# Taking the per-gather wait out of GpSimd's gather loop in a routed-experts stage

## The chip, the cores and the metric

One NeuronCore of a Trainium2 chip runs the whole kernel. The metric is the device time of one execution, in microseconds (us); lower is better. Times of the profile are counted from the first instruction.

## The reference

The model takes x of shape (16, 32, 32, 128) in fp32, 16384 tokens of width 128, through three layers: a windowed attention with an MLP, a landmark (Nystrom) attention with a pseudo-inverse, and a mixture of experts. Only the last matters here:

```python
hs = gelu(einsum('td,nfd->ntf', t, sw1) + sb1)          # 2 shared experts
shared = einsum('ntf,ndf->td', hs, sw2) + sb2.sum(0)
probs = softmax(t @ gate_w.T + gate_b)                   # 8 routed experts
top_v, top_i = top_k(probs, 2)
routed = ...                                             # the 2 chosen experts' outputs,
                                                         # weighted by top_v, per token
out = t + shared + routed
```

Each routed and shared expert is 128 -> 512 -> 128 with a GELU between.

## The kernel before

The kernel is written engine by engine: each engine has its own program, and the programs meet only at semaphores. Its phases follow one another: set-up, window attention, MLP, landmarks, pseudo-inverse, a "mix" phase, and the expert phase `phase_experts`, which begins about 3050 us into the span.

The mix phase, among much else, sends each token's row by an indirect DMA (a scatter of 128 rows, L1737, issued by GpSimd) to a place in DRAM (`xs`) that belongs to its expert; 16 scatters belong to each of the 16 images.

The expert phase works through 540 **chunks**. A chunk is one quarter (128 of the 512 hidden units) of one expert on 512 tokens:

- TensorE multiplies three fp16 products into a PSUM bank (`hidden`, L2356 to L2358) and signals `h_ps`.
- ScalarE reads the bank through GELU into `e_g` (L2204, fp32) and, in some chunks, a second time into `e_ghi` (L2209, fp16).
- VectorE makes `e_ghi` where ScalarE did not (L2300), then `e_glo`, the rest of the fp32 value in fp16 (L2302), and signals `lo_ok`, one count for each chunk.
- TensorE multiplies both halves by the second weight (`output`, L2375 to L2379; 12 matmuls) and signals `y_ps`. TensorE's order is `hidden(c + 2)`, then `output(c)`, so it runs two chunks ahead and no further.

The first 284 chunks (NRC) are the **routed** ones: 71 slots of 512 rows. Each slot's result goes to DRAM as `ys`. The last 256 chunks are the **shared** experts, 8 chunks for each of 32 half images; the 8 chunks of one half image are called a **turn** q here. In turn q, chunks 2 to 5 also carry VectorE's sums of the turn before: two `routed_sum` instructions (L2289) each, which add a gathered row of the routed result, weighted, to `e_acc`.

The gathered rows come from GpSimd's own program. For turn q it issues 8 indirect DMAs (L2188), each of 128 rows of 512 bytes, out of `ys` into one of two buffers `got`:

- ahead of the first turn it waits for all stores of `ys` (`y_out`);
- from q = 2 on it waits until the sums of turn q - 2 are done (`sum_ok`), since they read the buffer that it is about to fill; that is the case at chunk 5 of turn q - 1;
- ahead of each gather it waits for a count of `lo_ok`: gather number 2t + k of turn q is held until VectorE has finished 2t + k chunks of turn q.

VectorE waits for all 8 gathers of turn q (`got_in`) at chunk 2 of turn q + 1. SyncE's program loads `e_acc` and stores the result; it is not touched.

Of the kernel before, what the change touches and what calls it, by code (L numbers as in the profile page):

```python
# [41 lines left out]
FC = F // P  # L42
# [53 lines left out]
def build(nc, NB, A, out):  # L96

    _, _, _, KY, KX = window_constants()
    with ExitStack() as ctx:
# [5 lines left out]
        def sem(name):  # L105
            phase_sems.append(nc.alloc_semaphore(name))
            return phase_sems[-1]
# [1947 lines left out]
        def phase_experts(lnT, posA, wts):  # L2055

            NRC = NR * FC
            NQ = 2 * NB
            NC = NRC + NQ * 2 * FC
            with ExitStack() as c1:  # L2060
# [35 lines left out]
                h_ps, g_ok, hi_a, hi_v, lo_ok, y_ps = (sem("e_" + k) for k in "h_ps g_ok hi_a hi_v lo_ok y_ps".split())  # L2096
# [30 lines left out]
                with nc.Block() as block:  # L2127
# [47 lines left out]
                    @block.gpsimd  # L2175
                    def _(gp):
                        gp.memset(zero[:], 0.0).then_inc(zero_ok, 1)
                        gp.wait_ge(idx_ok, NE)
                        for k in range(2):
                            gp.wait_ge(y_out[k], 16 * ((NR - k + 1) // 2))  # L2180
                        for q in range(NQ):
                            if q >= 2:
                                gp.wait_ge(sum_ok, SUMS * (q - 1))
                            for t in range(4):
                                for k in range(2):
                                    i = k * NP + 4 * (q % 2) + t
                                    gp.wait_ge(lo_ok, NRC + 2 * FC * q + 2 * t + k)
                                    gp.indirect_dma_start(  # L2188
                                        out=got[:, q % 2, k, t, :], out_offset=None, in_=ys,
                                        in_offset=bass.IndirectOffsetOnAxis(idx[:, q // 2, i:i + 1], 0))\  # L2190
                                        .then_inc(got_in[q % 2], 16)
# [297 lines left out]
```

## Time and profile before

| | us |
|---|---|
| median of 3 runs | 3908.0 (3907.3 to 3926.5) |
| the profiled execution, its own time | 3907.3 |
| its span, first to last instruction | 3905.5 |
| TensorE busy | 3235.1 (83%) |
| VectorE busy | 2413.6 (62%) |
| ScalarE busy | 1589.2 (41%) |
| GpSimd busy | 1141.7 (29%) |

The shares are averages over phases that have different limits, so they don't say what sets the end of the expert phase. The views that do are the busy time by stretches, the waits of one engine, and the instructions of one engine in order of time. In these PE is TensorE, PEld its weight loads, DVE VectorE, ACT ScalarE, POOL GpSimd. PEclk is the TensorE clock that was granted, as a share of full speed. Ends of matmuls are modelled, which means that the record shows when TensorE took up a matmul, and a consumer that waits on its semaphore shows when it was really through.

### The profile page before, as it was taken

The page shows a single profiled execution, that of the slowest core. Times are in us where ns is not written, and L with a number is a line of the kernel's source. Part 1 is how long each engine was busy: PE and PEld are TensorE (multiplying, and loading weights), DVE is VectorE, ACT ScalarE, POOL GpSimd, SP SyncE. Part 2 cuts the span into 40 slices and gives each one's busy share as a digit, 9 for nine tenths or more (in the row PEclk, how much of TensorE's full clock was granted, in tenths as well). Part 3 has the DMA queues.
Part 4 walks back from the last instruction along what each step waited for, and adds up shares of the span by engine and source line. Part 5 has one row for each costly group of instructions (what it writes and reads, how often), then busy time and mean ns, then how long its engine had stood idle before and what let it go on. Part 6 is the DMA issues. An engine that isn't in the chain of part 4 may idle for free. (4 is left out here: it accounts for less than half of the span.)

```text
span 3905.5 us, 96986 instructions
## 1 busy us (share of the span) xinstructions
PE 3235.1 (83%) x35431; PEld 2362.5 (60%) x35431; DVE 2413.6 (62%) x6510; ACT 1589.2 (41%) x3175; POOL 1141.7 (29%) x1360
## 2 busy tenths in 40 slices
PE   2888888888886997999888888887884799988887
PEld 1565565656554775777787655665663466655555
DVE  2555555555554555888687776666664577766666
ACT  1444444444443442343300332332331577766665
POOL 0222222222222331111000155554556000035555
PEclk9656555565555998999998987777775899999999
DMA  2000000000000221000000011111111344432222
GB/s 85 15 17 16 16 17 16 17 16 17 17 16 21 68 73 39 22 21 21 6 4 4 26 44 39 43 40 37 42 33 46 94 95 98 94 84 76 78 77 72
DMA packets 298397, 162.23 MB, mean 42 GB/s; under 512 B 98300, under 2 KB 289160, under 8 KB 297736
## 3 DMA queue, kind: packets, MB, share of 16 engines
q1 hardware_dynamic: 281608, 123.16, 11.7%
q0 software_dynamic: 16384, 33.59, 2.9%
q8 instruction: 264, 4.33, 0.5%
q14 instruction: 141, 1.16, 0.1%
HBM read 66.74 MB, written 71.30 MB: 35 GB/s over the span
## 5 line engine op out<-in xcount | busy, mean ns | idle before, releaser
L2302 DVE TENSOR_TENSOR e_glo<-e_g,e_ghi 128x512 f16<-128x512 f32 x540 | 373.5, 692 | 250.2 <-ACT e_ghi L2209 201.1
L2204 ACT ACTIVATE e_g<-psum,b 128x512 f32<-128x512 f32 x540 | 370.3, 689 | 285.9 <-PE psum L2358 236.3
L2375 PE MATMUL psum<-w2hi,e_ghi 128*128 (+1 forms) x2160 | 399.1, 221 | 72.6 <-DVE e_glo L2302 62.8
L2188 POOL DMA_INDIRECT e_got<-ys_dram,e_idx x256 | 252.0, 984 | 609.2 <-DMA ys_dram<-e_yo 421.4
L2379 PE MATMUL psum<-w2hi,e_glo 128*128 (+1 forms) x2160 | 394.3, 220 | 6.9 <-issue 6.8
L2377 PE MATMUL psum<-w2lo,e_ghi 128*128 (+1 forms) x2160 | 393.9, 220 | 0.2
L2375 PEld LDWEIGHTS psum<-w2hi,e_ghi 128*128 128x128 f16 x2160 | 211.9, 98 | 211.4 <-issue 98.9
L592 DVE TENSOR_TENSOR pT<-pT,rpbx 128x512 f32<-128x512 f32 x128 | 90.0, 703 | 356.3 <-ACT pT L544 356.3
L1737 POOL DMA_INDIRECT xs_dram<-m_xt,m_idxl x256 | 262.9, 1027 | 114.4 <-issue 72.3
L479 POOL TENSOR_TENSOR rstd<-mv,eps 128x1 f32<-128x1 f32 x128 | 24.5, 191 | 824.8 <-DVE mv L637 824.8
L586 DVE TENSOR_REDUCE mx<-psum 128x16 f16<-128x1024 f32 x128 | 156.1, 1219 | 126.3 <-PE psum L663 126.1
L2377 PEld LDWEIGHTS psum<-w2lo,e_ghi 128*128 128x128 f16 x2160 | 212.5, 98 | 31.2 <-issue 1.9
L2209 ACT ACTIVATE e_ghi<-psum,b 128x512 f16<-128x512 f32 x334 | 228.5, 684 | 0.0
L696 PE MATMUL psum<-vd,pT 128*64 128x18 f32 x4096 | 225.4, 263 | 0.0
L696 PEld LDWEIGHTS psum<-vd,pT 128*64 128x64 f32 x4096 | 211.2, 209 | 13.2
L2379 PEld LDWEIGHTS psum<-w2hi,e_glo 128*128 128x128 f16 x2160 | 212.6, 98 | 3.0 <-issue 2.9
L2023 PEld LDWEIGHTS psum<-m_zd,m_p1T 128*128 128x128 f32 x1024 | 150.1, 225 | 79.2 <-issue 50.2
L544 ACT ACTIVATE pT<-psum 128x512 f32<-128x512 f32 x256 | 140.0, 605 | 118.2 <-PE psum L680 118.1
L1972 PE MATMUL psum<-m_klm,m_qT 128*128 128x512 f32 x256 | 187.1, 824 | 0.0
L2023 PE MATMUL psum<-m_zd,m_p1T 128*128 128x34 f32 x1024 | 157.7, 305 | 34.4 <-issue 18.9
L1753 ACT ACTIVATE m_p1T<-psum 128x512 f32<-128x512 f32 x128 | 76.4, 597 | 232.9 <-PE psum L1964 168.2
L492 POOL TENSOR_TENSOR pT<-pT,rpbx 128x512 f32<-128x512 f32 x128 | 162.2, 1267 | 22.1 <-ACT pT L544 22.1
(332 smaller groups left out, 8018.8 us busy)
## 6 DMA issues: line engine op xcount, KB each, us to landing
ys_dram<-e_yo SPq DMA_DIRECT2D x71, 256.0 KB
f_xm<-x_dram SPq DMA_DIRECT2D x32, 256.0 KB
mid_dram<-f_xm SPq DMA_DIRECT2D x32, 256.0 KB
l_t<-mid_dram SPq DMA_DIRECT2D x16, 512.0 KB
m_t<-mid_dram SPq DMA_DIRECT2D x16, 512.0 KB
res_dram<-m_rest SPq DMA_DIRECT2D x16, 512.0 KB
e_acc<-res_dram SPq DMA_DIRECT2D x32, 256.0 KB
out_dram<-e_acc SPq DMA_DIRECT2D x32, 256.0 KB
```

What stands on the lines that cost most here:

```text
L492: gp.tensor_tensor(p, p, e, ALU.mult).then_inc(pe_ok.sem, 1)
L696: i = pe.matmul(bank(7)[half(w), 2 * (HD + 1) * h:2 * (HD + 1) * (h + 1)], pT[:, q.odd, j, w, N * g:N * g + N], vd[:, q.u, 2 * q.odd + w, ...
L1737: gp.indirect_dma_start(out=xs, out_offset=bass.IndirectOffsetOnAxis(idxl[w.odd][:, k, t:t + 1], 0), in_=xt16[w.odd][:, t].rearrange("p h ...
L1972: pe.matmul(bank(2 + q.r), qT[q.odd][:, q.t * P:(q.t + 1) * P], klm[q.odd][:].rearrange("p h l -> p (h l)"), start=True, stop=True)\
L2023: i = pe.matmul(bank(6)[:, n * h:n * h + n], p1T[:, j.r, h, :], zd[j.odd][:, h].rearrange("p a d -> p (a d)"), start=True, stop=True)
L2188: gp.indirect_dma_start(out=got[:, q % 2, k, t, :], out_offset=None, in_=ys, in_offset=bass.IndirectOffsetOnAxis(idx[:, q // 2, i:i + 1], 0))\
L2204: ac.activation(g32[:, c % 4, :], bank(c % 4), ACT.Gelu, bias=bias, scale=1.0 / WSCALE)\
L2209: ac.activation(ghi[:, c % 4, :], bank(c % 4), ACT.Gelu, bias=bias, scale=1.0 / WSCALE)\
L2302: ve.tensor_tensor(glo[:, c % 4, :], g32[:, c % 4, :], ghi[:, c % 4, :], ALU.subtract)\
L2375: pe.matmul(o, ghi[:, c % 4, g], w2hi[:, e, f, :], start=first and t == 0, stop=False, skip_group_check=True)
L2377: pe.matmul(o, ghi[:, c % 4, g], w2lo[:, e, f, :], start=False, stop=False, skip_group_check=True)
L2379: i = pe.matmul(o, glo[:, c % 4, g], w2hi[:, e, f, :], start=False, stop=True, skip_group_check=True)
```

## The change

One line goes: GpSimd no longer waits for `lo_ok` ahead of each gather. The wait for `y_out` ahead of all gathers and the wait for `sum_ok` ahead of each turn from q = 2 on stay. Nothing else differs; the computation is the same.

```diff
                         for q in range(NQ):
                             if q >= 2:
                                 gp.wait_ge(sum_ok, SUMS * (q - 1))
                             for t in range(4):
                                 for k in range(2):
                                     i = k * NP + 4 * (q % 2) + t
-                                    gp.wait_ge(lo_ok, NRC + 2 * FC * q + 2 * t + k)
                                     gp.indirect_dma_start(
```

## Rows read from the trace of the kernel before

**Rows 1.** The page: busy time of each engine, and TensorE's clock in 40 slices.
```profile
PE 3235.1 (83%) x35431; PEld 2362.5 (60%) x35431; DVE 2413.6 (62%) x6510; ACT 1589.2 (41%) x3175; POOL 1141.7 (29%) x1360
...
PEclk9656555565555998999998987777775899999999
```

**Rows 2.** Busy time by stretch: routed chunks, shared chunks (us, then each engine, PEclk, DMA, GB/s).
```profile
3054.00:3452.00 398.00, 392.11 (x4250) 269.74 (x4249) 291.47 (x511) 279.14 (x429) 0.00 (x0) 1.00 0.41 94
3452.00:3896.00 444.00, 366.48 (x3818) 241.97 (x3817) 289.72 (x598) 276.70 (x447) 250.15 (x255) 0.97 0.27 76
```

**Rows 3.** Line L2188, the gathers: durations, starts, and what GpSimd waited for before them.
```profile
L2188 POOL DMA_INDIRECT e_got<-ys_dram,e_idx x256: 950/957/1446, 3458.4 to 3897.2; - x128
...
  DVE e_glo L2302: 125.2, 110
```

**Rows 4.** Waits of ScalarE, routed chunks, 3054 to 3452 us (sum, times, longest).
```profile
ACT e_g L2204 <- PE psum L2358: 109.9, 149, 1.2
```

**Rows 5.** Waits of ScalarE, shared chunks, 3458 to 3896 us.
```profile
ACT e_g L2204 <- PE psum L2358: 125.5, 114, 3.0
ACT e_g L2204 <- DMA x_dram<-x: 28.2, 9, 4.5
ACT e_g L2204 <- issue: 10.4, 12, 3.0
```

**Rows 6.** GpSimd in order of time, 3649 to 3664.5 us (start, us, instruction, idle before).
```profile
3651.20 0.96 POOL L2188 DMA_INDIRECT e_got<-ys_dram,e_idx  x1 [2.22 <-DVE e_glo L2302]
...
3658.84 0.96 POOL L2188 DMA_INDIRECT e_got<-ys_dram,e_idx  x1 [0.30 <-issue]
3663.96 0.95 POOL L2188 DMA_INDIRECT e_got<-ys_dram,e_idx  x1 [4.16 <-DVE e_glo L2302]
```

**Rows 7.** TensorE in order of time, 3656.3 to 3657 us.
```profile
3656.47 0.38 PE L2358 MATMUL psum<-lnT,w1lo 128*128 128x512 f16 x1
```

**Rows 8.** ScalarE in order of time, 3650 to 3663 us.
```profile
3655.56 0.69 ACT L2204 ACTIVATE e_g<-psum,b 128x512 f32<-128x512 f32 x1 [1.48 <-PE psum L2358]
...
3661.33 1.27 ACT L2204 ACTIVATE e_g<-psum,b 128x512 f32<-128x512 f32 x2 [4.50 <-DMA x_dram<-x]
```

**Rows 9.** GpSimd in order of time, 3636 to 3647 us.
```profile
3636.31 0.95 POOL L2188 DMA_INDIRECT e_got<-ys_dram,e_idx  x1 [1.67 <-DVE e_glo L2302]
...
3646.19 1.19 POOL L2188 DMA_INDIRECT e_got<-ys_dram,e_idx  x1 [1.35 <-DVE e_glo L2302]
```

**Rows 10.** Busy time by stretch: single turns (13, 14, 28), and 29 turns together.
```profile
3635.30:3647.30 12.00, 9.91 (x105) 6.34 (x105) 9.17 (x19) 8.65 (x14) 6.85 (x7) 1.00 0.30 84
3647.30:3663.30 16.00, 12.23 (x122) 7.77 (x122) 9.18 (x19) 8.99 (x15) 7.81 (x9) 0.90 0.32 87
...
3842.50:3858.40 15.90, 12.15 (x122) 7.69 (x121) 9.14 (x19) 8.96 (x15) 7.69 (x8) 0.89 0.32 88
...
3484.10:3885.30 401.20, 332.79 (x3464) 219.94 (x3465) 266.00 (x551) 251.70 (x406) 226.57 (x231) 0.97 0.27 77
```

**Rows 11.** GpSimd in order of time, the scatters of the mix phase, 2681 to 2691 us.
```profile
2680.97 1.01 POOL L1737 DMA_INDIRECT xs_dram<-m_xt,m_idxl  x1 [0.15 <-issue]
...
2687.35 0.96 POOL L1737 DMA_INDIRECT xs_dram<-m_xt,m_idxl  x1 [0.30 <-issue]
```

**Rows 12.** ScalarE in order of time, mix phase, 2681 to 2691 us.
```profile
2681.81 0.67 ACT L1763 ACTIVATE m_e<-m_e 128x512 f32<-128x512 f32 x1
2688.13 0.60 ACT L1753 ACTIVATE m_p1T<-psum 128x512 f32<-128x512 f32 x1 [5.65 <-PE psum L1964]
```

**Rows 13.** ScalarE in order of time, 3460 to 3478 us.
```profile
3460.57 0.69 ACT L2204 ACTIVATE e_g<-psum,b 128x512 f32<-128x512 f32 x1
...
3476.00 0.69 ACT L2204 ACTIVATE e_g<-psum,b 128x512 f32<-128x512 f32 x1 [0.88 <-PE psum L2358]
```

**Rows 14.** The chain of work that ended last, 3893 us to the end.
```profile
3897.21 2.52 DMA e_got<-ys_dram,e_idx
...
3899.75 0.36 DVE e_acc L2289
```

## The prediction

> **What bounds the kernel now.** I read the page first, only to place the change: GpSimd is busy 29% of the span and TensorE 83% [rows 1], but the line that goes acts in the last 450 us alone. So the second view is the busy time by stretch [rows 2]. The 284 routed chunks take 398 us, 1.40 us each, with TensorE busy 392.1 us: there TensorE sets the pace. The shared chunks, the same work for TensorE, run from 3452 us; 29 whole turns (2 to 30) take 401.2 us [rows 10], which is 13.83 us a turn or 1.73 a chunk. By the routed pace a turn would be 8 x 1.40 = 11.2 us. So 2.6 us are lost in each turn, and neither VectorE (266.0 of 401.2 us) nor ScalarE (251.7) is full. What differs in the shared chunks is VectorE's sums, and the gathers of GpSimd.
>
> Third, who waits. In the routed chunks ScalarE never waits more than 1.2 us for TensorE's product [rows 4]; in the shared chunks it waits up to 3.0, and 9 times up to 4.5 us "for a DMA" that has nothing to do with it [rows 5]. Such a label means that the profile found no due releaser. So I went to the instructions in order of time. In turn 14 GpSimd issues 7 gathers back to back from 3651.20 to 3658.84, one each 1.27 us [rows 6]. TensorE took up the last matmul of a `hidden` at 3656.47 [rows 7], which should end at 3656.85; ScalarE, idle, starts on that product only at 3661.33, after 4.50 us of waiting [rows 8]. That is 1.5 us after the last gather of the run left GpSimd (3658.84 + 0.96 = 3659.80). In turn 13 there are also 7 gathers, but over 9.88 us with pauses [rows 9], and the turn takes 12.0 us; turn 14 takes 16.0 and turn 28, of the same kind, 15.9 [rows 10]. The same shows where nothing waits for `lo_ok`: in the mix phase, over a run of 6 scatters each 1.28 us apart [rows 11], ScalarE sits idle 5.65 us for a product of TensorE [rows 12]. My reading: TensorE's results are signalled late while indirect DMAs follow each other closely, and hardly at all when they come with pauses. This is inferred from what stands beside what; the trace names no cause.
>
> **The change, step by step.**
>
> 1. The wait itself. 110 of the 256 gathers waited for VectorE's `e_glo`, 125.2 us in all [rows 3]. GpSimd has nothing else to do in this phase, so those 125 us are worth nothing by themselves. A saved semaphore instruction on GpSimd is worth nothing either, for the same cover.
>
> 2. When gathers are issued now. GpSimd is free for turn q once the sums of turn q - 2 are done, at chunk 5 of turn q - 1, but `lo_ok` holds the first gather until all of turn q - 1 is done, and each next one a chunk longer. This wait is also a governor: if TensorE's signals come late, VectorE stops, `lo_ok` stops, and so do the gathers. It shows at 3663.96, where a gather waited 4.16 us after the stall [rows 6].
>
> 3. When they are issued after. All 8 gathers of a turn go in one run of 8 x 1.27 = 10.2 us, from chunk 5 of the turn before; in turns 0 and 1 all 16 go together, from 3458.4 [rows 3] for 20.3 us. The data is there at least 3 chunks earlier than now. VectorE reads them only then, so earlier data brings nothing, but for the very end: there the last sums begin at 3899.75, when the last gather has landed (3897.21 + 2.52 = 3899.73) [rows 14], right behind other work of VectorE, so this is worth 0.1 us.
>
> 4. What closeness costs. Turn 14 has what every turn will have: a run of 7 beside one more gather. I take 16.0 us for a turn [rows 10]. For turns 2 to 30: 29 x (16.0 - 13.83) = +62.9 us. The clock that was granted in turns 14 and 28 fell to 0.90 and 0.89, against 1.00 in turn 13; the 16.0 includes that.
>
> 5. The beginning. Two runs of 5 stand there already. Between the `e_g` of 3460.57 and that of 3476.00 lie 5 chunks in 15.4 us [rows 13], against 7.0 by the routed pace. With 16 in one run, about 6 more gathers are close. The price of one is (16.0 - 12.0) / 7 = 0.57 us by turns 13 and 14: +3 us.
>
> 6. The end. Turn 31 loses its 8 gathers, which were issued a turn earlier. It took about a light turn, 12.0, and goes to 11.2 at best: -1 us with the 0.1 of step 3.
>
> Sum: 3907.3 + 62.9 + 3 - 1 = **3972 us**. It is made against the profiled execution (its own time 3907.3, span 3905.5); the median of the runs is 0.7 above it, which changes nothing.
>
> Bounds of step 4. From below: closeness costs nothing, each gather costs the same wherever it lies, 0. A gain can't be excluded (rival B). From above: the stretch of [rows 13] lost 15.4 - 7.0 = 8.4 us over some 11 gathers, 0.77 each; 8 of them make 11.2 + 6.1 = 17.3 us a turn, +101, and the sum 4010. I take the turns 14 and 28 since they are the nearest in kind and hold VectorE's sums too.
>
> One rule speaks against this. The trace shows ScalarE waiting 4.50 us for a product amid gathers [rows 8]. The Trainium skill, "SBUF — State Buffer", section "SBUF: two separate sides", says that engine ports and DMA ports are disjoint, and that TensorE never waits on anyone there. By that rule gathers can't hold TensorE, the order of gathers is free, and the time stays at 3907; what it would then leave open is the 4.50 us.
>
> **The rivals.**
>
> A. No effect. The lateness goes with the number of gathers, or with VectorE's sums, and not with closeness. For it: 256 gathers before and after, and VectorE has its sums in both. Against it: turns 13 and 14 have the same sums (9.17 and 9.18 us of VectorE), 12.0 against 16.0 us. Time: 3907. The page just named leads here. 0.18.
>
> B. Faster. The lateness is paid once for each run of gathers and not for each gather in it. Now a turn breaks its gathers into several runs (in turn 13 over 9.88 us with pauses [rows 9]) and pays more than once, 2.6 us in all; after, there is one run a turn. If a run costs a fixed 1.3 us, half of that, the change gives 30 x 1.3 = 39 us, 3868. It decides for a gain as soon as a run of 8 costs less than the 2.6 us lost now. Against it: the run of 7 in turn 14 alone held ScalarE 4.50 us. 0.12.
>
> C. Slower still. Each run leaves TensorE idle long enough that the granted clock falls to half in every turn. Turn 14 with 0.90 over 16 us means half clock for some 3.2 us. If the clock stays at half for the whole run of 10.2 us, TensorE's work in it takes up to 3.4 us longer than in turn 14, +100 us over 30 turns: 4072. For it: the mix phase, with scatters all through, was granted 0.7 for long [rows 1]. Against it: that phase does other work. 0.08.
>
> **How the numbers follow.** The forecast, slower by closeness, has 0.62, and its own range is 3935 to 4015: from half of step 4 to the upper bound. A has 0.18, B 0.12, C 0.08. The range for 8 in 10 takes in the forecast and A and leaves out B and most of C: 3900 to 4030. About 0.5% (20 us) is what a measurement can tell here from no change: faster 0.12, same 0.18, slower 0.62 + 0.08 = 0.70.
>
> **What would show it.** Step 1: no wait of L2188 for `e_glo` is left. Step 3: 8 gathers 1.26 to 1.27 us apart in each turn and then 5 to 6 us of pause, started at chunk 5 of the turn before; 16 at 3458. Step 4: turns of about 16 us; ScalarE's longest waits 4 to 6 us in every turn and not in 9 places; PEclk about 0.90 in 3484 to the end. Step 6: the last turn free of gathers at the routed pace, with 11.2 us. It is wrong if turns of 8 close gathers take under 14 us: then the runs of turns 14 and 28 were the mark of something else, which made both the run and the stall.

## The result and the profile after

The changed kernel takes 4015.6 us (median; 4003.8 to 4026.1) against 3915.4 us (3907.3 to 3926.5) for the kernel before in the same comparison: a ratio of 1.026, 95% interval 1.022 to 1.030. Forecast were 3972 us, 3900 to 4030.

The busy time by stretch of the changed kernel: turn 0, turn 1, turns 2 to 30 together, and the start of turn 31 (us of the stretch, then PE, PEld, DVE, ACT and POOL busy, PEclk, DMA share, GB/s).

```profile
3459.40:3471.00 11.60, 11.60 (x136) 8.50 (x134) 6.91 (x12) 8.96 (x14) 4.57 (x5) 1.00 0.39 110
3471.00:3497.30 26.30, 15.69 (x112) 8.64 (x111) 9.32 (x19) 8.85 (x14) 14.72 (x15) 0.68 0.18 49
...
3497.30:3989.00 491.70, 371.39 (x3484) 240.92 (x3482) 269.86 (x551) 254.03 (x407) 236.97 (x232) 0.89 0.23 63
3989.00:4005.00 16.00, 11.76 (x113) 7.68 (x109) 9.32 (x19) 7.52 (x12) 6.07 (x7) 0.89 0.16 47
```

The 29 turns take 491.7 us where they took 401.2 [rows 10]: 16.96 us each instead of 13.83, +90.5 us. VectorE and ScalarE did the same work (269.9 and 254.0 us against 266.0 and 251.7). The shared stage thus holds nearly all of the difference of the two spans, 4012.6 - 3905.5 = 107.1 us: turn 0 -0.8, turn 1 +7.1, turns 2 to 30 +90.5, from turn 31 to the end +3.4. The rest, +6.9, came before the stage began, where nothing was changed. Over all runs below the first chunk of the expert phase began anywhere from 3043 to 3072 us, so the time of a single execution carries up to some 15 us either way that belong to no edit here, and I compare turns.

What GpSimd waited for at the gathers of the changed kernel (L2187 there, one line up).

```profile
L2187 POOL DMA_INDIRECT e_got<-ys_dram,e_idx x256: 950/956/1466, 3465.2 to 3995.9; - x128
...
  DVE e_acc L2288: 200.3, 30
```

The 110 waits for `e_glo` [rows 3] are gone; in their place stand 30 waits for the sums that free a buffer, one for each turn from 2 on, 6.7 us each. GpSimd in order of time, the gathers of one turn:

```profile
3512.23 0.95 POOL L2187 DMA_INDIRECT e_got<-ys_dram,e_idx  x1 [0.30 <-issue]
3513.49 0.99 POOL L2187 DMA_INDIRECT e_got<-ys_dram,e_idx  x1 [0.30 <-issue]
...
3520.33 0.95 POOL L2187 DMA_INDIRECT e_got<-ys_dram,e_idx  x1 [0.30 <-issue]
3526.84 1.16 POOL L2187 DMA_INDIRECT e_got<-ys_dram,e_idx  x1 [5.55 <-DVE e_acc L2288]
```

They follow each other at 1.26 us and then pause, as rows 6 showed for turn 14. TensorE in that run, then ScalarE, in order of time:

```profile
3515.10 0.38 PE L2357 MATMUL psum<-lnT,w1lo 128*128 128x512 f16 x1
...
3516.41 0.38 PE L2357 MATMUL psum<-lnT,w1lo 128*128 128x512 f16 x1
```
```profile
3515.85 0.69 ACT L2203 ACTIVATE e_g<-psum,b 128x512 f32<-128x512 f32 x1 [1.71 <-PE psum L2357]
...
3519.60 0.69 ACT L2203 ACTIVATE e_g<-psum,b 128x512 f32<-128x512 f32 x1 [2.48 <-DMA x_dram<-x]
3522.58 0.69 ACT L2203 ACTIVATE e_g<-psum,b 128x512 f32<-128x512 f32 x1 [2.29 <-DMA x_dram<-x]
```

Each of these records of TensorE is the last matmul of a product, and ScalarE reads the products in their order: the one taken up at 3515.10, of chunk 3 of turn 3, is read at 3519.60, and the one taken up at 3516.41, of chunk 4, at 3522.58. By its record the second ended at 3516.79 (3516.41 + 0.38), so it reached ScalarE 5.8 us late. (That the read at 3519.60 belongs to a chunk 3 shows without counting: no `e_ghi` of ScalarE follows it, and of every four chunks only the fourth has that made by VectorE.)

The signals were late here, and not only the work. The trace also records the semaphore updates: TensorE signalled an output at 3522.50, the product of chunk 4 at 3522.55, an output at 3522.68, the next product at 3522.73 and an output at 3522.86, five signals within 0.36 us after none for 2.9 us. Between the first and the last of them lie two products and two outputs. The three matmuls of one product alone are taken up 0.22 us apart, 0.65 us in all, so this work can't have been done within 0.36 us.

The waits of ScalarE over turns 2 to 30 (sum, times, longest) show how common that became, here before:

```profile
ACT e_g L2204 <- DMA x_dram<-x: 21.0, 6, 4.5
```

and in the changed kernel:

```profile
ACT e_g L2203 <- DMA x_dram<-x: 118.0, 40, 5.9
ACT e_g L2203 <- PE psum L2357: 110.5, 93, 5.9
```

The waits that have no due releaser were 6 in these turns, 21.0 us (9 in the whole of the shared chunks [rows 5]); now they are 40, 118.0 us. The clock that was granted over the same turns fell from 0.97 [rows 10] to 0.89. In the page's 40 slices of 100 us each, the last five are all 9 before [rows 1], and here:

```profile
PEclk6655656565566998999899876776767999989888
```

### The profile page after: what moved, and what is told of

It is laid out like the page before. It is cut to its first block and busy times, and to the rows that moved or that the text cites. A ratio compares the mean times of both kernels' runs of the same rounds, so it can differ in the third digit from the quotient of the medians.

```text
span 4012.6 us, 96955 instructions
## 1 busy us (share of the span) xinstructions
PE 3287.7 (82%) x35431; PEld 2392.7 (60%) x35431; DVE 2411.7 (60%) x6510; ACT 1591.1 (40%) x3175; POOL 1145.0 (29%) x1360
## 3 DMA queue, kind: packets, MB, share of 16 engines
q14 instruction: 141, 1.16, 0.1%
## 5 line engine op out<-in xcount | busy, mean ns | idle before, releaser
L2374 PE MATMUL psum<-w2hi,e_ghi 128*128 (+1 forms) x2160 | 415.5, 225 | 104.6 <-issue 54.5
L2187 POOL DMA_INDIRECT e_got<-ys_dram,e_idx x256 | 262.3, 1025 | 692.0 <-DMA ys_dram<-e_yo 422.6
L2378 PE MATMUL psum<-w2hi,e_glo 128*128 (+1 forms) x2160 | 410.9, 225 | 15.7 <-issue 15.0
L2376 PE MATMUL psum<-w2lo,e_ghi 128*128 (+1 forms) x2160 | 411.0, 225 | 6.0 <-issue 5.7
```

What stands on the lines that cost most here:

```text
L2187: gp.indirect_dma_start(out=got[:, q % 2, k, t, :], out_offset=None, in_=ys, in_offset=bass.IndirectOffsetOnAxis(idx[:, q // 2, i:i + 1], 0))\
L2374: pe.matmul(o, ghi[:, c % 4, g], w2hi[:, e, f, :], start=first and t == 0, stop=False, skip_group_check=True)
L2376: pe.matmul(o, ghi[:, c % 4, g], w2lo[:, e, f, :], start=False, stop=False, skip_group_check=True)
L2378: i = pe.matmul(o, glo[:, c % 4, g], w2hi[:, e, f, :], start=False, stop=True, skip_group_check=True)
```

## The experiments

Twelve kernels ran, in three sets, each beside the kernel before. "A turn" is the mean of turns 2 to 30 in one profiled execution of each, from the first `e_glo` of turn 2 to the first of turn 31. Over the same turns "late" is the time from the recorded end of a product's last matmul to ScalarE's start on it, the mean of the 232 chunks and the longest; without late signals it is 0.04 us. "Data wait" is how long VectorE waited in all for gathered rows to land. A turn can lose time by either.

| run | a turn, us | late, mean (longest), us | data wait, us | ratio to before (95%) |
|---|---|---|---|---|
| before | 13.83 | 1.19 (5.84) | 0 | 1 |
| changed | 16.96 | 1.90 (7.44) | 0 | 1.026 (1.022 to 1.030) |
| e1 as early, one per chunk | 15.36 | 1.44 (5.85) | 0 | 1.015 (1.010 to 1.019) |
| e2 late, close | 18.74 | 2.15 (7.63) | 0 | 1.037 (1.031 to 1.043) |
| e3 no gathers | 10.66 | 0.04 (0.04) | 0 | 0.978 (0.974 to 0.982) |
| e4 plain copies | 10.67 | 0.04 (0.04) | 0 | 0.973 (0.969 to 0.978) |
| e5 1.45 us apart | 14.39 | 1.58 (7.41) | 0.5 | 1.003 (1.001 to 1.005) |
| e6 VectorE's count + 2 | 14.03 | 1.01 (5.01) | 17.2 | 1.000 (0.998 to 1.001) |
| e7 TensorE's count | 12.70 | 0.88 (3.10) | 2.5 | 0.991 (0.989 to 0.993) |
| e8 half the rows | 17.82 | 1.97 (7.45) | 0 | 1.033 (1.030 to 1.035) |
| e9 TensorE's count, spaced | 12.80 | 0.57 (3.43) | 20.5 | 0.992 (0.990 to 0.995) |
| e10 TensorE's count + 2 | 13.76 | 0.29 (1.74) | 71.8 | 0.998 (0.997 to 1.000) |
| e11 short sums | 17.51 | 1.96 (7.40) | 0 | 1.028 (1.024 to 1.032) |
| e12 1.66 us apart | 14.13 | 0.04 (0.05) | 78.9 | 1.000 (0.999 to 1.002) |

### Where the gathers lie, and how close (e1, e2)

```diff
-                                    gp.wait_ge(lo_ok, NRC + 2 * FC * q + 2 * t + k)
+                                    gp.wait_ge(lo_ok, NRC + 2 * FC * q + 2 * t + k - (3 if q else 0))   # e1
```
```diff
-                                    gp.wait_ge(lo_ok, NRC + 2 * FC * q + 2 * t + k)
+                                    if t == 0 and k == 0:                                               # e2
+                                        gp.wait_ge(lo_ok, NRC + 2 * FC * q)
```

> Each gather waits for VectorE's count again, but for a count three chunks lower (from turn 1 on): the gathers are as early as in the changed kernel, and still held one per chunk. Theory (closeness: late signals come from gathers that follow each other within 1.3 us and have no governor): about the kernel before, 3900 to 3930 us, turns of 13.5 to 14.2 us. Rival 1 (earliness: the gathers now fall on other chunks, those without VectorE's sums, and lose more there): near the changed kernel, 3985 to 4020 us.

> One wait for VectorE's count ahead of the first gather of each turn, at the value of the kernel before, and then all 8 gathers back to back: late and close. Closeness: near the changed kernel, 3985 to 4020 us, runs of 8 in each turn. Earliness: near the kernel before, 3900 to 3930 us.

Busy time over turns 2 to 30 of e1:
```profile
3475.80:3921.30 445.50, 357.61 (x3484) 235.23 (x3482) 268.71 (x551) 253.85 (x406) 234.16 (x233) 0.91 0.25 70
```
and of e2:
```profile
3506.40:4050.00 543.60, 403.41 (x3481) 259.22 (x3479) 270.09 (x552) 254.11 (x406) 228.04 (x233) 0.81 0.20 57
```

e2 speaks against earliness: gathers as late as before, but in one run, cost 18.7 us a turn, more even than the early run, and 4069 us in all, above the 3985 to 4020 expected. Why it costs more than the early run stays open. e1 met neither expectation. It has the wait, one count per chunk, and still takes 15.4 us. A lower count gives credit: when VectorE stops, GpSimd may still issue three gathers more. In e1 163 of the 255 steps from one gather to the next are shorter than 1.5 us, in the kernel before 121, in the changed one 201. So what matters is a close run without pause, and a looser wait protects less.

### What a gather costs, and which gathers (e3, e4)

```diff
-                        for q in range(NQ):                     # e3: gathers in turns 0 and 1 only
-                            if q >= 2:
-                                gp.wait_ge(sum_ok, SUMS * (q - 1))
+                        for q in range(2):
...
-                                ve.wait_ge(got_in[q % 2], 16 * 8 * (q // 2 + 1))
+                                ve.wait_ge(got_in[q % 2], 16 * 8)
```
```diff
-                                    gp.wait_ge(lo_ok, NRC + 2 * FC * q + 2 * t + k)
-                                    gp.indirect_dma_start(      # e4: plain copies, 64 KB each
-                                        out=got[:, q % 2, k, t, :], out_offset=None, in_=ys,
-                                        in_offset=bass.IndirectOffsetOnAxis(idx[:, q // 2, i:i + 1], 0))\
+                                    r = P * ((8 * q + 2 * t + k) % 280)
+                                    gp.dma_start(out=got[:, q % 2, k, t, :], in_=ys[r:r + P, :])\
```

> Leaves out the gathers of turns 2 to 31; the sums of those turns read the rows that turns 0 and 1 brought, so VectorE's work is the same. If gathers alone cause the late signals: turns of 11.2 to 12.0 us from turn 2 on and no wait of ScalarE above 1.5 us, 3840 to 3865 us in all. If VectorE's sums cause a part: turns of 12.5 us and more, above 3870 us.

> The changed kernel (no wait per gather) with each indirect gather replaced by a plain copy of 128 consecutive rows of the same table, 128 rows of 512 bytes, also issued by GpSimd: it computes with wrong rows, the same amount. If it is the indexed form that holds TensorE's signals: near the kernel without gathers, 3840 to 3880 us. If any DMA of GpSimd does it: 3980 to 4030 us as the changed kernel.

Busy time over turns 2 to 30 of e3, and its longest waits of ScalarE there:
```profile
3500.70:3809.70 309.00, 309.00 (x3483) 220.51 (x3481) 260.82 (x551) 259.78 (x407) 0.00 (x0) 1.00 0.17 50
```
```profile
ACT e_g L2202 <- PE psum L2356: 41.5, 87, 0.7
```
and of e4, with its only waits of ScalarE of this kind, then GpSimd's line:
```profile
3480.80:3790.20 309.40, 309.28 (x3485) 220.65 (x3483) 261.15 (x552) 259.94 (x407) 130.95 (x233) 1.00 0.34 100
```
```profile
ACT e_g L2202 <- PE psum L2356: 41.8, 87, 0.7
```
```profile
L2188 POOL DMA_DIRECT2D e_got<-ys_dram x256: 544/544/767, 3465.0 to 3792.0; - x128
```

Without gathers TensorE is busy all the time (309.0 of 309.0 us) and a turn takes 10.66 us, less than the 11.2 that I had taken from the routed chunks. VectorE's sums are all in this run, so they cost nothing. The gathers cost 3.2 us a turn before, 0.40 each, and 6.3 after, 0.79 each. All of the loss is theirs, and both runs came out under the times expected (3828.6 and 3807.7 us), since I had the base turn too long.

e4 moves the same bytes in as many packets, closer together (8 within 4.3 us), from the same engine, and costs nothing at all. What remains is the indexed form of the instruction: 0.96 us on GpSimd against 0.54. It isn't the amount of traffic. (e4 also reads 128 consecutive rows where a gather reads scattered ones; an indexed gather of consecutive rows wasn't run, so the two aren't set apart here. e8 below speaks against the rows.)

### Spacing against a governor (e5, e12, e6, e7, e9, e10)

```diff
-                                    gp.wait_ge(lo_ok, NRC + 2 * FC * q + 2 * t + k)
                                     gp.indirect_dma_start(...).then_inc(got_in[q % 2], 16)
+                                    if q or t or k:             # e5: pace is 256 wide; e12: 512
+                                        gp.wait_ge(paced, 8 * q + 2 * t + k)
+                                    gp.memset(pace[:], 0.0).then_inc(paced, 1)
```
```diff
-                                    gp.wait_ge(lo_ok, NRC + 2 * FC * q + 2 * t + k)
+                                    gp.wait_ge(lo_ok, min(NRC + 2 * FC * q + 2 * t + k + 2, NC))   # e6
+                                    gp.wait_ge(y_ps, NRC + 2 * FC * q + 2 * t + k)                 # e7, e9
+                                    gp.wait_ge(y_ps, min(NRC + 2 * FC * q + 2 * t + k + 2, NC))    # e10
```

e9 has the wait of e7 and the fill of e5.

> The changed kernel with a small fill of a spare tile on GpSimd behind each gather, so that gathers are about 1.6 to 1.7 us apart instead of 1.26, and nothing else holds them. Closeness (the gap of 1.26 us is what costs): turns of 12.5 to 14 us, as the kernel before or better, 3880 to 3915 us in all. Governor (any steady stream costs; what helped was that gathers stopped whenever TensorE's signals were late): turns of 15 us and more, above 3940 us.

> The changed kernel with a fill of twice the size behind each gather, about 1.7 to 1.9 us apart, no governor. Third point of the series 1.26 us apart (17.0 us a turn) and 1.45 (14.4): closeness says 12.5 to 14.5 us a turn, bounded from below by 8 gathers' own time of about 14 us; if the loss is per gather and not by closeness, 14.4 us or more, and long waits of ScalarE as many as with 1.45.

> The kernel before with every gather held for two chunks more of VectorE's count than now (the count is capped at its last value). The other end of the series in which a count 3 lower gave turns of 15.4 us and the kernel before 13.8. If what matters is how much credit the gathers have while VectorE is stopped: the same or a little less than before, turns of 12.5 to 13.8 us, 3870 to 3915 us. If the place in the turn matters more: 14.5 us and more, as the close and late gathers had 18.7.

> The kernel before with each gather held by TensorE's own count of finished outputs instead of VectorE's count, at the same value. A gather can then only follow a signal of the engine that is held up. Governor: fewer gathers fall in a stall, turns of 11.5 to 13.5 us, 3840 to 3900 us. If only the mean spacing matters: as before, 13.8 us and 3900 to 3930 us.

> The kernel before with both remedies: each gather held by TensorE's count of finished outputs, and a small fill on GpSimd behind each. If closeness and the missing governor each cost something of their own: below the 12.7 us a turn of the TensorE count alone, 11.5 to 12.5 us, 3850 to 3880 us. If the governor already does what spacing does: 12.7 us again or more, as a fill only delays gathers.

> Each gather held by TensorE's count of finished outputs, at a value two higher (capped at the last). The credit theory says that less credit is better still or equal, 12 to 12.8 us a turn; if the place in the turn matters, it is worse, 13.5 us and more.

Busy time over turns 2 to 30 of e5:
```profile
3478.70:3896.10 417.40, 325.25 (x3477) 214.82 (x3475) 269.73 (x552) 253.93 (x407) 317.45 (x471) 1.00 0.27 75
```
of e12, with its longest waits of ScalarE:
```profile
3492.60:3902.30 409.70, 329.65 (x3483) 232.38 (x3481) 268.15 (x551) 259.81 (x407) 370.23 (x462) 0.95 0.28 75
```
```profile
ACT e_g L2208 <- PE psum L2362: 127.1, 88, 6.0
```
and its waits of VectorE for gathered rows:
```profile
DVE e_acc L2293 <- DMA e_got<-ys_dram,e_idx: 78.9, 29, 4.5
```
of e7, with its waits of ScalarE, then of GpSimd:
```profile
3489.40:3857.80 368.40, 328.20 (x3478) 213.63 (x3475) 272.41 (x551) 253.17 (x406) 251.24 (x232) 1.00 0.31 84
```
```profile
ACT e_g L2204 <- PE psum L2358: 106.7, 131, 2.9
ACT e_g L2204 <- DMA x_dram<-x: 4.4, 4, 1.8
```
```profile
POOL e_got L2188 <- PE psum L2379: 78.0, 108, 2.0
```
of e9:
```profile
3483.20:3854.50 371.30, 321.34 (x3485) 218.77 (x3483) 270.96 (x551) 254.81 (x407) 323.60 (x464) 0.99 0.30 83
```
of e10, the waits of VectorE for gathered rows:
```profile
DVE e_acc L2289 <- DMA e_got<-ys_dram,e_idx: 71.8, 29, 3.0
```

A gap of 1.45 us instead of 1.26 takes a turn from 17.0 to 14.4 us, so closeness does count; this is between the two ranges that I had expected for e5. With gaps of 1.66 us, none closer in the whole run, TensorE's signals are not late at all: ScalarE starts on every product within 0.05 us of its recorded end. Spacing alone does away with the late signals. The turn of e12 is 14.1 us all the same, for another reason. At 1.66 the 8 gathers of a turn fill 13.3 of its 14.1 us, GpSimd is busy 370.2 of 409.7 us, and the rows land late: VectorE waits for them once in each of the 29 turns, 2.7 us on average. ScalarE's waits of up to 6.0 us stand behind that, since TensorE is held by VectorE. So e12 doesn't show what a spaced gather costs TensorE; it shows that this spacing no longer fits into a turn.

A wait on TensorE's own count gives the shorter turn: 12.7 us, though 132 of the steps between gathers are still shorter than 1.5 us. A gather can then only follow an output that TensorE has signalled, and when a signal is late the next gather is held. The waits without a due releaser fall from 6 to 4 over the 29 turns, and the longest of them from 4.5 to 1.8 us; the data wait is 2.5 us in all. e7 is faster than the kernel before, 0.991 (0.989 to 0.993), 3885.5 us. Both remedies together (e9) give 12.8 us and 0.992, which the runs can't tell from e7; these two are the fastest kernels here that leave nothing out. The fill does make the signals less late, 0.57 us on average against 0.88, but the rows land later and VectorE waits 20.5 us for them, so nothing is gained.

Tighter isn't better without end: with a count 2 higher VectorE's wait gives 14.0 us (13.8 before) and TensorE's 13.8 (12.7). By the theory of credit I had expected equal or less. The signals are less late in both, as that theory has it: 1.01 us against 1.19 with VectorE's count, 0.29 against 0.88 with TensorE's. But the gathers then lie two chunks nearer to the sums that need them, and VectorE waits for the rows, 17.2 us in e6 and 71.8 in e10. The best place is a trade between late signals and late rows, and e7 is nearest to it of those tried.

### Rows or instructions, and VectorE's part (e8, e11)

```diff
-                                        out=got[:, q % 2, k, t, :], out_offset=None, in_=ys,
-                                        in_offset=bass.IndirectOffsetOnAxis(idx[:, q // 2, i:i + 1], 0))\
+                                        out=got[0:64, q % 2, k, t, :], out_offset=None, in_=ys,
+                                        in_offset=bass.IndirectOffsetOnAxis(idx[0:64, q // 2, i:i + 1], 0))\
```
```diff
-                                a = acc[:, q % 3, t, :]
+                                a = acc[:, q % 3, t, 0:8]       # e11, and got[:, q % 2, k, t, 0:8]
```

Both on top of the changed kernel; e8 also fills `got` with zeros once, ahead of all gathers.

> The changed kernel with gathers of the first 64 of each 128 rows (the other half of the sums reads zeros), still 256 gathers, close as in the changed kernel if GpSimd takes as long for one. If the loss goes with the rows or bytes moved: half of the 6.3 us that a turn loses, turns of about 13.8 us, 3905 to 3925 us. If it goes with the number of instructions: turns of 16 to 17 us, 3985 to 4020 us.

> The changed kernel with VectorE's sums of gathered rows done on 8 of the 128 columns (the rest is left out), so that VectorE has far less beside its part for TensorE; the gathers are unchanged. If the loss lies between gathers and TensorE alone: turns of 15.5 to 17 us still. If it needs VectorE's long sums as well: turns below 14 us.

Busy time over turns 2 to 30 of e8:
```profile
3504.20:4021.10 516.90, 391.18 (x3484) 249.16 (x3482) 270.03 (x552) 253.86 (x406) 227.99 (x233) 0.84 0.17 45
```
and of e11:
```profile
3496.70:4004.60 507.90, 379.04 (x3471) 245.63 (x3472) 242.67 (x552) 254.52 (x407) 233.54 (x232) 0.86 0.22 60
```

Half the rows cost no less (17.8 against 17.0 us a turn, above even the 16 to 17 expected), so the loss goes with the number of indexed instructions and not with rows or bytes; a gather of 64 rows takes GpSimd 0.91 us and they follow each other at 1.22 us. With short sums VectorE has 27 us less to do over the 29 turns and the turn is 17.5 us, above even the range expected: VectorE's sums have no part in the loss.

## Why the prediction was right, and where it was off

**The bound and the reading.** That GpSimd's indirect DMAs make TensorE's signals late was read from turns 13 and 14 and from the mix phase. e3 and e4 show it directly: no indexed gather, no late signal. e12 shows that closeness is what does it: as many gathers as in the changed kernel, 1.66 us apart, no late signal. One pairing in the reading was off by a product. Two products stood behind the stall of turn 14, and ScalarE at 3661.33 started on the earlier of them, whose record ended at 3655.53; the one taken up at 3656.47 it started at 3661.92. The product was 5.8 us late, and the 4.50 us of ScalarE's wait understate it. Rival A (the lateness goes with the number of gathers, or with VectorE's sums) is refuted by the changed kernel itself, by e2 and by e11.

**Step 1**, the wait was worth nothing: the 125 us of waits went and nothing came of them.

**Step 2**, the wait as a governor: right, and it matters more than the prediction made of it. The sum was built on closeness alone. e7 shows that gathers often 1.26 us apart, but held when a signal is late, lose 2.0 us a turn, where those of the changed kernel lose 6.3. That spacing has a price of its own, late rows (e12), the prediction did not have; it had no need of it, as rows come early in the changed kernel.

**Step 3**, one run of 8 per turn: right in the spacing (1.26 us), the run of 16 at the start and the place, behind the sums of chunk 5. In time that is 2.1 to 4.9 us ahead of the next turn (3526.84, with turn 4 beginning at 3529.0), so most of a turn's run lies inside the turn itself. Step 6 did not draw that conclusion.

**Step 4** is the term that was mis-sized: +62.9 us forecast, +90.5 measured. The turn of 16.0 us, read from turns 14 and 28, was 16.96 on average. By e3 the base is 10.66, so a close gather costs 0.79 us. The bound from above had 0.77 for it, from the first stretch, and was the better row; set on the base of 11.2 it gave 17.3 us. The two turns had one run of 7 with a lighter turn ahead of it (12.0 us each), not one after another; whether that is why they were shorter isn't shown.

**Rival C**, half clock for a whole run of 10.2 us in every turn, did not come, though the clock fell. The granted clock over the 29 turns was 0.89, with 0.97 before; at half clock for the rest, that is 108 us against 24, or 3.7 us a turn, near the 3.2 of turn 14. If all of TensorE's work in those extra 84 us was stretched twofold, it is 42 of the 90.5 us; TensorE's busy time did grow by 38.6 us (371.4 against 332.8). But e5 has a clock of 1.00 and loses more a turn than before all the same, so turns get longer without a lower clock as well. No run sets its share apart.

**Step 5**, turn 1: +3 us forecast; turns 0 and 1 together came to +6.3.

**Step 6** failed: the last turn was to lose its gathers and 1 us. It went against step 3: a run of 10.2 us that begins at chunk 5 of turn 30 reaches well into turn 31. Of its 8 gathers 6 start inside turn 31 (up to 3995.9), and the stretch from there to the end took 3.4 us more.

**Rival B**, a fixed price for each run of gathers: refuted by the changed kernel itself, where one run a turn costs 6.3 us and the several of before 3.2, and by e2.

**The rule.** Twenty-nine turns with plain copies from GpSimd take 309.4 us at 100 GB/s, those without any copy 309.0. The Trainium skill, "SBUF — State Buffer", section "SBUF: two separate sides", says that engine and DMA ports are disjoint and TensorE waits on no one. For the plain transfers this case agrees with it. From the rule the prediction had drawn that gathers can't hold TensorE; with the indexed ones ScalarE waited up to 5.9 us for TensorE's products, and there the measurement decides. That a port has a part in it no run here shows.

What stays open is how an indexed gather holds TensorE's signals. The runs say what it is not: bytes, the number of rows or packets, VectorE's sums, or the place in the turn alone. In the changed kernel TensorE also paused 63 times for more than 0.1 us (27 us in all, 1.16 at most, turns 2 to 30) between matmuls of one product or output, where the program has it wait for nothing; before there were 8 such pauses (6.5 us), in e3, e4, e7 and e12 none.

## What to carry to other kernels

A wait that looks like waste may be a governor: before you take it out, see what the freed instructions will do when they come one after another, and look in the trace for a place where they already do. Count an indexed DMA on GpSimd as a cost to TensorE (0.4 us each as before, with pauses, 0.8 us in a run, here) even where GpSimd, the DMA queues and the data are all early. If it can't be avoided, keep them apart (1.66 us did it here, 1.45 did not), or tie each one to a count of the engine that it disturbs. Then look whether the rows still land in time: where they did not (e10, e12), the gain was gone.

## What was not expected of the hardware

- A wait that the profile puts down to a DMA long done, on an engine behind TensorE, was the mark of a late TensorE signal: 6 of them before, 40 after over the same turns, none without indexed gathers and none with gathers 1.66 us apart. It understates the lateness: in the changed kernel ScalarE started on a product up to 7.4 us after its last matmul's recorded end.
- A plain copy of 64 KB from GpSimd took 0.54 us of its time and cost TensorE nothing, 8 of them within 4.3 us; an indexed one took 0.96 us and cost a turn 0.4 to 0.8 us, and one of 64 rows in a run no less than one of 128.
- TensorE's signals came late in bunches: five within 0.36 us, for work that takes longer than that.
